# Moving the next tile's norm and the weight staging inside a period, and splitting the later weight loads, in an eight-core GLA and RWKV kernel

## The edit

In every period of the first half the next tile's norm (`ln_apply`, `ln_pair`) moves from behind the second Q copy to the first K copies. A period now makes three blocks of the later weights, all behind the norm; before, periods 3 to 10 made one ahead of it (its load issued in the period before) and two behind, and the others two. 42 blocks instead of 36 are made in the first half. SyncE stores the norm before it loads x of the tile after. In the second half Wr is fetched behind the load of tile 2's operand; tiles 12 to 14 make no blocks; the last two tiles of the Wr products are written out, with the first loads of the stage after them ahead of Wk2, and Wk2 is fetched in portions between stores.

```diff
     def stages_of(p):
-        if p == 2:
-            return [], [0, 1]
-        if p <= 10:
-            u = 2 + 3 * (p - 3)
-            return [u], [u + 1, u + 2]
-        return [], [26 + 2 * (p - 11), 27 + 2 * (p - 11)]
+        return range(3 * (p - 2), 3 * (p - 1))
     def late_stages(q):
-        return [34 + 2 * q, 35 + 2 * q] if 0 < q < L - 1 else []
+        return [40 + 2 * q, 41 + 2 * q] if 0 < q < 12 else []
...
 # ScalarE, periods 2 to 15
             put_k(p, 0)
-            for u in head:
-                stage_scale(u)
+            ln_apply(p + 1, 0)
+            ln_apply(p + 1, 1)
             put_k(p, 2)
+            ln_pair(p + 1)
             put_k(p, 4)
             put_k(p, 6)
             gate(p)
-            for u in head:
-                stage_high(u, None)
             gla_scores(p - 1, 0)
+            stage_scale(b0)
             put_q(p, 0)
+            stage_high(b0, p + 1)
             put_q(p, 2)
-            ln_apply(p + 1, 0)
-            ln_apply(p + 1, 1)
-            ln_pair(p + 1)
             gla_out(p - 1, 0)
             gla_scores(p - 1, 1)
+            stage_scale(b1)
             put_q(p, 4)
+            stage_high(b1, None)
             put_q(p, 6)
             gla_out(p - 1, 1)
-            stage_scale(behind[0])
+            stage_scale(b2)
             put_v(p, 0, 0)
-            stage_high(behind[0], p + 1)
+            stage_high(b2, None)
             prep(p, 0)
             put_v(p, 0, 1)
-            stage_scale(behind[1])
             put_v(p, 1, 0)
             prep(p, 1)
             put_v(p, 1, 1)
-            stage_high(behind[1], None)
...
 # SyncE, periods 2 to 15
-            head, behind = stages_of(p)
-            for u in head:
-                stage_store(u)
+            b0, b1, b2 = stages_of(p)
             if p == 2:
                 store_o(0)
+            turn_dma(p + 1)
+            stage_load(b0, p + 1)
             if p + 2 < nt:
                 load_x(p + 2)
-            turn_dma(p + 1)
-            stage_load(behind[0], p + 1)
-            stage_store(behind[0])
-            stage_load(behind[1], None)
+            stage_store(b0)
+            stage_load(b1, None)
+            stage_store(b1)
+            stage_load(b2, None)
             store_o(p - 1)
-            stage_store(behind[1])
-            if p < 10:
-                stage_load(behind[1] + 1, None)
+            stage_store(b2)
...
 # SyncE, start of the second half
         load_o(2)
+        fetch_halved("wr", "high")
+        y.wait_ge(*done("o_mm", 0, 3))
+        fetch_halved("wr", "", (0, 1, 2, 5, 6))
         store_o(L)
         y.wait_ge(*done("o_lo", 2, "b"))
         load_o(3)
-        fetch_halved("wr", "high")
         store_x2(1)
         y.wait_ge(*done("lnd", 0, 1))
-        fetch_halved("wr", "")
-
-        stage_load(36, None)
+        fetch_halved("wr", "", (3, 4))
+
+        stage_load(42, None)
...
 # SyncE, from the last tiles of Wr to Wk2
+        store_ln(L)
+        load_ln(1)
+        y.wait_ge(*done("o_mm", L, 4))
+        fetch_halved("wk2", "high", range(4))
+        store_r(L - 1, 0)
+        store_r(L - 1, 1)
+        fetch_halved("wk2", "high", range(4, 7))
+        fetch_halved("wk2", "", range(1))
+        load_ln(2)
+        store_r(L - 1, 2)
+        store_r(L - 1, 3)
+        fetch_halved("wk2", "", range(1, 7))
+        load_x2_again(1)
...
```

More of the change, by code:

```diff
@@ L313, in stages_of @@
     def stages_of(p):
-        if p == 2:
-            return [], [0, 1]
-        if p <= 10:
-            u = 2 + 3 * (p - 3)
-            return [u], [u + 1, u + 2]
-        return [], [26 + 2 * (p - 11), 27 + 2 * (p - 11)]
-    def stage_before_pair(p):
-        head = stages_of(p - 1)[0]
-        return head[0] if head else stages_of(p - 2)[1][-1]
+        return range(3 * (p - 2), 3 * (p - 1))
     def late_stages(q):
-        return [34 + 2 * q, 35 + 2 * q] if 0 < q < L - 1 else []
-    def made_early(q):
-        return q >= L - 1
+        return [40 + 2 * q, 41 + 2 * q] if 0 < q < 12 else []
     ring = {"next": 0, "freed": {}, "bank": {}}
@@ L678, in tensor_program @@
             if q > 0:
-                products("r", q, xr_h, xr_l, SEVEN[:5])
+                products("r", q, xr_h, xr_l, SEVEN)
             if q == L - 2:
@@ L682, in tensor_program @@
                 turn_chunk(L, 1)
-            if q > 0:
-                products("r", q, xr_h, xr_l, SEVEN[5:])
         products_feat("k2", 1, xk_h, xk_l, SEVEN)
@@ L745, in ln_pair @@
                 if p > 3:
-                    s.wait_ge(*done("stage_l", stage_before_pair(p)))
-                    s.wait_ge(*done("stage_out", stage_before_pair(p)))
+                    s.wait_ge(*done("stage_l", stages_of(p - 2)[-1]))
+                    s.wait_ge(*done("stage_out", stages_of(p - 2)[-1]))
                 else:
@@ L1123, in scalar_program @@
         normal(1, 1)
-        for q in range(nt):
+        for q in range(L - 1):
             for u in late_stages(q)[:1]:
@@ L1128, in scalar_program @@
             if q > 0:
-                if not made_early(q):
-                    r_high(q, "a")
+                r_high(q, "a")
                 r_high(q, "b")
[L1132 to L1135, removed]
+            if q > 1:
+                first_product("o", q + 2, ("c21", "r", q - 1))
             if q + 3 < nt:
                 o_high(q + 3, "a")
[L1138 to L1141, removed]
+            turn_chunk(q + 1, 0)
+            turn_chunk(q + 1, 1)
+            r_previous(q + 1)
             for u in late_stages(q)[1:]:
@@ L1147, in scalar_program @@
                 first_product("o", 3, ("c21", "o", 2))
[L1148 to L1155, removed]
+            else:
+                first_product("r", q, ("c21", "o", q + 2))
+            residual(q + 2, 0)
+            residual(q + 2, 1)
+            if q == L - 2:
+                r_high(L - 1, "a")
             if q > 0:
                 receptance(q, 1, 1)
-            if q + 2 < nt:
-                normal(q + 2, 0)
+            normal(q + 2, 0)
+            if q == L - 2:
+                normal(L, 1)
             if q > 0:
                 receptance(q, 0, 0)
[L1162 to L1166, removed]
+            if q < L - 2:
                 normal(q + 2, 1)
-            if q == L - 2:
+            else:
+                r_high(L - 1, "b")
                 turn_chunk(L, 0)
@@ L1172, in scalar_program @@
                 receptance(q, 0, 1)
+            if q == L - 2:
+                r_previous(L)
+            if q > 0:
                 receptance(q, 1, 0)
+        first_product("r", L - 1, ("c21", "r", L - 2))
+        receptance(L - 1, 1, 1)
+        r_high(L, "a")
+        receptance(L - 1, 0, 0)
+        k_previous(1)
+        receptance(L - 1, 0, 1)
+        r_high(L, "b")
+        receptance(L - 1, 1, 0)
+        first_product("r", L, ("c21", "r", L - 1))
+        k_high(1, "a")
+        k_high(1, "b")
+        receptance(L, 1, 1)
+        receptance(L, 0, 0)
+        receptance(L, 0, 1)
+        k_previous(2)
+        receptance(L, 1, 0)
         first_product("k2", 1, ("c21", "r", L))
-        k_previous(2)
         k_high(2, "a")
@@ L1456, in vector_program @@
         for p in range(2, L):
-            head, behind = stages_of(p)
+            b0, b1, b2 = stages_of(p)
             ln_stats(p + 1, 0)
             ln_stats(p + 1, 1)
+            ln_pair(p + 1)
             gla_scores(p - 1, 0)
-            for u in head:
-                stage_low(u)
             if p == 2:
@@ L1465, in vector_program @@
             scan(p, 0)
-            ln_pair(p + 1)
+            stage_low(b0)
             gla_scores(p - 1, 1)
             scan(p, 1)
+            stage_low(b1)
             gla_rms(p - 1, 0)
@@ L1471, in vector_program @@
             gla_rms(p - 1, 1)
-            stage_low(behind[0])
+            stage_low(b2)
             prep_qk(p, 0)
@@ L1477, in vector_program @@
             put_v(p, 1, 1)
-            stage_low(behind[1])
         gla_scores(L - 1, 0)
@@ L1516, in vector_program @@
         fourth_sum("o", 2)
-        for q in range(nt):
-            if q < L - 1:
-                carry(q + 1)
+        for q in range(L - 1):
+            carry(q + 1)
             for u in late_stages(q)[:1]:
@@ L1523, in vector_program @@
             if q > 0:
-                if not made_early(q):
-                    operand_low("r", q, "a", xr_l, ru, xr_h)
+                operand_low("r", q, "a", xr_l, ru, xr_h)
                 operand_low("r", q, "b", xr_l, ru, xr_h)
[L1527 to L1532, removed]
-                mix("r", q + 1, ru, ln2T, mur)
[L1534 to L1538, removed]
+                second_sum("o", q + 2)
+                fourth_sum("o", q + 2)
+            corner22("o", q + 2)
+            if q > 0:
+                mix("r", q + 1, ru, ln2T, mur)
+            corner12("o", q + 2)
+            corner21("o", q + 2)
+            out_moments(q + 2, 0)
+            out_moments(q + 2, 1)
             if q == 0:
```

(83 more changed lines are left out.)

## What the kernel has to compute

```python
def attn(x):                                  # gated linear attention, 8 heads of 128
    q = silu(x @ Wq.T); f = sigmoid(x @ Wk.T); k = 1 - f; v = x @ Wv.T
    S = exp(log_sigmoid(f)) * S + k v^T       # per token and head
    return rmsnorm(q . S) @ Wo.T
def ffn(x):
    xr = mu_r * x + (1 - mu_r) * x_prev;  xk = mu_k * x + (1 - mu_k) * x_prev
    return sigmoid(xr @ Wr.T) * (square(relu(xk @ Wk2.T)) @ Wv2.T)
x = x + layernorm(attn(layernorm(x)))
x = x + layernorm(ffn(layernorm(x)))          # x: [2, 16384, 1024] float32
```

## The kernel as it stood

| what | value |
| --- | --- |
| median of 3 runs | 2621.66 us (2618.69 to 2624.64) |
| profiled execution | 2636.76 us, its slowest core's span 2635.0 us |
| TensorE busy, share of the span | 2477.6 us, 94% |
| ScalarE, VectorE, GpSimd busy | 51%, 52%, 44% |
| TensorE busy from 200 to 900 us, granted clock | 641.9 us of 700, 0.95 to 1.00 |
| TensorE busy from 900 to 1300 us, granted clock | 397.2 us of 400, 1.00 |
| TensorE busy from 1300 to 1500 us, granted clock | 172.6 us of 200, 0.96 and 0.90 |
| TensorE busy from 1500 to 1900 us, granted clock | 397.7 us of 400, 1.00 |
| TensorE busy from 1900 to 2100 us, granted clock | 168.7 us of 200, 0.90 and 0.93 |

### Its profile

One profiled execution on the slowest core, in us unless ns is written; L12 is line 12 of the kernel. 1 busy time (PEld: TensorE's weight loads), 2 busy tenths in 40 slices (PEclk: granted clock), 3 DMA queues, 4 the chain that ended last, 5 costly groups with the idle time before them and its releaser, 6 DMA issues.

```text
span 2635.0 us, 57122 instructions; the slowest of 8 cores (2605.6 to 2635.0 us)
## 1 busy us (share of the span) xinstructions
PE 2477.6 (94%) x21256; PEld 1712.6 (65%) x21256; DVE 1379.0 (52%) x2231; ACT 1346.7 (51%) x1763; POOL 1163.0 (44%) x964
## 2 busy tenths in 40 slices
PE   7999899988998999999987999999987999999997
PEld 7677777676776877777743444444445777677763
DVE  5534333343333443334455777767752576666765
ACT  6645545555454555545644565555543444554442
POOL 0413433234422334433456666666624555555441
PEclk9999999999999999999998999999998999999998
DMA  7032243322343322332547566567477333343222
GB/s 235 25 74 68 55 91 87 81 74 60 91 87 71 74 72 63 87 80 71 168 148 210 160 193 180 157 174 202 145 187 247 97 96 115 129 129 97 100 95 97
DMA packets 310272, 308.05 MB, mean 117 GB/s; under 512 B 183152, under 2 KB 248944, under 8 KB 307952
## 3 DMA queue, kind: packets, MB, share of 16 engines
q1 hardware_dynamic: 310000, 304.41, 41.2%
HBM read 161.23 MB, written 128.45 MB: 110 GB/s over the span
## 4 chain that ended last, share of the span: by engine, by line
PE 49%; DMA 11%; POOL 11%; ACT 9%; issue 7%; DVE 7%; SPq 5%; ACTq 0%; DVEq 0%; POOLq 0%
PE ps L525 24%; PE ps L541 10%; PE ps L373 7%; DMA ln_scr<-lnp 4%; PE ps L362 3%; POOL ebk L1664 2%; PE ps L386 2%; POOL kt_l L1666 2%; POOL ebk L1670 2%; DMA ln<-ln_scr 2%; DMA st_f<-woT 2%; SPq L1913 1%; POOL st_f L1695 1%; SPq L1893 1%; DMA st_f<-wrT 1%
## 5 line engine op out<-in xcount | busy, mean ns | idle before, releaser
L373 PE MATMUL ps<-lnh,wq 128*128 128x256 bf16 x1920 | 324.7, 277 | 26.9 <-ACT kf L762 26.9
L373 PE MATMUL ps<-lnh,wk 128*128 128x256 bf16 x1920 | 315.2, 273 | 0.0
L362 PE MATMUL ps<-wv,lnh 128*128 128x512 bf16 x1056 | 314.0, 379 | 0.0
L541 PE MATMUL ps<-xk_h,wk_h 128*128 128x128 f16 x1792 | 304.9, 220 | 8.8 <-POOL xk_l L1742 4.5
L541 PE MATMUL ps<-xk_h,wk_l 128*128 128x128 f16 x1792 | 304.9, 220 | 0.0
L541 PE MATMUL ps<-xk_l,wk_h 128*128 128x128 f16 x1792 | 304.8, 220 | 0.0
L373 PE MATMUL ps<-lnl,wq 128*128 128x256 bf16 x960 | 265.8, 277 | 0.0
L373 PE MATMUL ps<-lnl,wk 128*128 128x256 bf16 x960 | 261.7, 273 | 0.0
L1270 DVE TENSOR_TENSOR vt_l<-ps,vt_h 128x512 bf16<-128x512 f32 x66 | 44.8, 690 | 408.7 <-ACT vt_h L781 408.7
L1623 POOL TENSOR_TENSOR rrc<-rv,mhalf 128x1 f32<-128x1 f32 x33 | 18.2, 550 | 480.1 <-DVE rv L1315 480.1
L373 PEld LDWEIGHTS ps<-lnh,wq 128*128 128x128 bf16 x1920 | 188.7, 99 | 54.2 <-issue 30.4
(11 more groups left out here) (185 smaller groups left out, 6561.8 us busy)
## 6 DMA issues: line engine op xcount, KB each, us to landing
ou<-o_scr SPq DMA_DIRECT2D x33, 512.0 KB, 5.7
ln<-ln_scr SPq DMA_DIRECT2D x16, 1028.0 KB, 11.0
xt<-xN SPq DMA_DIRECT2D x16, 1024.0 KB, 6.9
o_scr<-os SPq DMA_DIRECT2D x16, 1024.0 KB, 5.5
x<-xN SPq DMA_DIRECT2D x16, 1024.0 KB, 7.6
x_scr<-x SPq DMA_DIRECT2D x16, 1024.0 KB, 5.7
r_scr<-rf SPq DMA_DIRECT2D x64, 256.0 KB, 4.5
x<-x_scr SPq DMA_DIRECT2D x16, 1024.0 KB, 8.2
```

The source lines that it names most:

```text
L362: m = t.matmul(out[:], xo[:, ci, js], wo[:, ci, half(h)], start=ci == 0 and n == 0, stop=ci == NCH - 1 and n == 2)
L373: m = t.matmul(out[:, os], wo[:, ci, ds], xo[:, ci, ts], start=k == 0 and ci == 0 and n == 0, stop=k == 1 and ci == NCH - 1 and n == 2)
L541: m = t.matmul(out[:, fs], wo[:, SLOT[i], c, fs], xo[:, SLOT[i], cs], start=f == 0 and c == 0 and n == 0 and opens(q, i), stop=f == 3 and ...
```

## Measured

The edit hardly moved the run time (+0.34%).

The changed kernel is slower: the ratio of its time to that of before is 1.0034, with a 95% interval of 1.0021 to 1.0047, about 9 us. The medians of 9 runs, 2635.41 us against 2619.81 us, lie further apart than the ratio says, because some executions were disturbed and the ratio leaves them out.

What follows compares the result with a forecast made beforehand. TensorE was taken to bound the kernel with 2477.6 us of the 2635.0 us span. Terms 14 - 16 - 20 = -22 us gave 2600 us, leaned to 2603 us for the serial blocks, range 2562 to 2642 us.

Steps and rivals of the forecast that it cites:

- 14 us lost in the first half: First half, periods of later-weight blocks: a loop of 78 to 80 us in all 14, about 14 us lost, unsure by 30 us.
- 16 us won where Wr starts: Start of Wr: fetching earlier removes TensorE's 14.4 us wait, behind a load held by the fetch, and some slow clock: minus 16 us.
- 20 us won where Wk2 starts: Start of Wk2: 31 of 200 us idle, 21.4 us of a load behind the fetch; load now first: minus 20 us.
- ScalarE's wait for a block: First half: leaves the V products, returns at the first Q copy, which frees the third Q product's bank; 7.6 us before.
- The 79.5 us: First half before the change, 900 to 1300 us: ScalarE's repeat from 600.14 to 679.60, taken for about 8 periods.
- the 58 us: First half before the change: TensorE's idle time between 200 and 900 us, put mostly to late ScalarE copies.
- The reason named: Start of Wk2: the chain holds 21.4 us of a load behind the fetch; the load now goes first.
- A rival reason: First half: the norm's 5 us at the head of the K copies is what costs; no chance given.

## Review

### Why the prediction was wrong

The prediction was 2603 us, 2562 to 2642 us, and 0.66 for faster; the kernel came out 0.34% (9 us) slower. It summed three terms: 14 us lost in the first half, 16 us won where Wr starts and 20 us won where Wk2 starts.

- **The main cause.** The first half's new order costs more than both starts of later weights give back. With the first half alone changed the kernel took 1.0106 times the time of before (28 us more), with the second half alone changed 0.988 (31 us less). Within the first half the loss is the third weight block that periods 11 to 15 now make: these five became 6.9 us longer each, from 369.0 to 403.5 us in all, while the nine periods before them, eight of which made three blocks already, stayed within 5 us (744.5 and 739.7 us). A third block costs this much because ScalarE waits for the first block's load ahead of the first Q copy, and because the three blocks run one after another. In the changed kernel TensorE waits 64.4 us for that copy, in 13 periods. With only this wait moved behind the two first Q copies the kernel ran 1.3% (35 us) faster than the changed one, and the first half ended 30 us earlier. With the first block of every period left out instead it ran 95 us faster than the changed one, 60 us more than the move gave.

- **The wait was named, and it came.** The prediction said that ScalarE's wait for a block would come back at the first Q copy, that this copy frees the bank of the third Q product, and that three blocks would run one after another until the V products. The trace after shows this: ScalarE stands 8.24 us at that wait and TensorE 4.64 us for the bank, and GpSimd's sums for the second block begin 10.4 us after those for the first (653.7 and 664.0 us), where the prediction had estimated 10 us a block.

- **Why the wait's place matters.** ScalarE works in order, so a wait holds everything behind it: for 8.24 us it did not make a Q copy whose product (634.2 us, 5.3 us long) had been done since about 639.5 us. The Trainium skill's page "Perfetto Trace Analysis" (Tensor Engine Instruction) calls the queues of ScalarE, VectorE and GpSimd "strict FIFO"; the trace agrees.

- **The step that failed is the size of the first half's term.** The prediction took a loop of 78 to 80 us in all 14 periods after, against about 79.5 us in 8 periods and 74 to 76 us in the others before, and put the loss at 14 us. The middles of these figures give 20 us, so the 14 us leaned low by its own terms. Measured in the mean of the cores, the periods after take 81.7 us (79.1 to 86.2 us on the slowest core). Before, the eight with three blocks took 82.1 us, period 2 took 87.6 us and the last five 73.8 us. So both loops with three blocks were taken some 3 us too short. In the eight periods that had three blocks before as well, the two errors cancel. In the last five they don't: these were taken to lose some 4 us each, and lost 6.9 us each. The 79.5 us was read from one pair of rows, and that period was the shortest of the eight. The first half became 28 us longer in the trace, 36 us against the kernel with only the second half changed.

- **What makes the loop after 3 us longer than was taken.** The estimate names no slower clock behind the wait. TensorE's two Q products behind the 4.6 us of waiting ran in a window with a granted clock of 0.82 and took 12.9 us instead of 10.6. These products stand in the loop itself: the first V product comes behind them, and GpSimd makes the third block's sums only behind a small step of the output's norm, whose product TensorE makes behind that V product (V copy at 677.0 us, sums at 679.5 us). As an estimate from the traces, 74.4 us for a period in which TensorE hardly waits, 5.0 us of mean waiting and 2.3 us of slower products make 81.7 us.

- **The page on the clock agrees.** The Trainium skill's page "TensorE: Matmul & The Clock Gate" (Part 1, What's actually happening) says that the array's clock goes to 1.2 GHz after idling and back to 2.4 GHz once it has been busy. By that, a wait costs more than its own length, and the trace agrees: 4.6 us of waiting came with 2.3 us of slower products behind it.

- **A reading that was too narrow.** The prediction put the 58 us that TensorE idled from 200 to 900 us before mostly to late copies of ScalarE. From 200 to 1000 us only 24.7 us are waits for ScalarE's K copies; 32.5 us are waits for copies of VectorE (masked scores 21.2 us, V products 11.3 us). In total, times, longest:

```profile
PE ps L373 <- ACT kf L762: 24.7, 17, 3.7
PE ps L496 <- DVE A_l L1302: 21.2, 8, 3.3
PE ps L481 <- DVE vt_l L1270: 11.3, 5, 4.2
```

- **Wr: 16 us expected, 6 to 11 us found.** The stage up to the last Wo product became 11.1 us shorter (617.2 to 606.1 us), 6.3 us against the kernel with the first half alone changed, and the new second half behind the old first half took 6.8 us off it. The longest wait there fell from 14.4 us to 7.1 us, not to nothing: with the fetch gone from the chain, the moments, mixes and operand parts on VectorE and ScalarE are the next chain, and the granted clock from 1420 to 1440 us is 0.57.

- **Wk2: 20 us expected, 19 to 25 us found.** The stretch from the last Wo to the first Wk2 product went from 90.3 to 65.8 us, and from 84.4 us where only the first half was changed. The reason named, a load behind the whole fetch, was right. What is left is 10.5 us of waiting for a copy of r, held up by a store that stands in SyncE's queue among the fetch's portions.

- **The chances.** An error of 30 us was allowed on the first half's term. The 28 us in the trace are within it, and the time of 1.0034 within the range of 2562 to 2642 us, but the sign of the sum hung on that term alone, and 0.66 for faster was too sure.

- **The norm's place costs little or nothing.** A rival reason was that the norm's 5 us of ScalarE at the head of the K copies delay them. With two blocks a period and the norm at the head, TensorE was busy for 992.8 of 1000 us at full clock, the kernel took 0.967 times the time of before, and periods 11 to 15 took 371.8 us, against 369.0 us for two blocks with the norm at its old place.

What stays open is how much of the last 60 us is the third block's load and how much its work on ScalarE, GpSimd and VectorE; no run took one without the other. It also wasn't tried to move the wait and keep 36 blocks in the first half.

### What to carry to other kernels

An engine that runs in order and copies PSUM out should not wait for an optional load ahead of a copy that frees a bank: moving one such wait by two copies was worth 35 us here. Before work is spread evenly over the periods of a loop, look which periods have slack: here the five that got a third block lost 34.5 us, and the nine before them, which got one block more in all, won 5 us at most. Estimate a loop by its mean over all of its periods and cores, not by one pair of rows, and add to a wait on TensorE what the slower clock behind it costs when the next products stand in the same loop.

### What the runs showed of the hardware beyond what was expected

The clock's loss shows over the whole first half. In the 1000 us from 200 to 1200 us the mean granted clock was 0.96 in the changed kernel, 0.98 in the one with the wait moved, and 1.00 in the one with two blocks, and TensorE's longest waits were 6.8 us, 4.3 us and 2.3 us. A Q product of 48 matmuls took 5.3 us at full clock and, in the mean of two, 6.4 us behind a wait of 4.6 us.

A second finding is that the fetch of Wk2 in portions did not make room for the small stores between them at once: a store of r of 256 KB lies on the chain with 19.4 us, against a median of 4.1 us from issue to landing for all of these stores. It was issued right behind four portions of 512 KB each.
